# Dividing the attention output of a head pair instead of the probabilities, and scattering queue entries in four parts

## The edit

The probabilities stay unscaled. The row sums of a pair's four units are collected and inverted at once; GpSimd spreads the inverses over 128 columns, TensorE transposes them (four 128x128 transposes for each pair), ScalarE copies them out of PSUM, and VectorE multiplies the pair's output with them. The low part of the output is then computed by GpSimd. The scatter of the queue entries is issued in four parts, one for each of four pairs, and its end is waited for in the next batch. The core of the diff:

```diff
@@ -847,14 +847,18 @@
         part = sb("a_part", [P, 2, 2, D])
         ao = sb("a_ao", [P, NB, D])
         nmax = sb("a_nmax", [P, P_RING, 2])
-        den = sb("a_den", [P, P_RING, 2])
-        rden = sb("a_rden", [P, P_RING, 2])
+        den = sb("a_den", [P, 2, NB, 2])
+        rden = sb("a_rden", [P, 2, NB, 2])
+        rden_wide = sb("a_rden_wide", [P, NB, P])
+        over_den = sb("a_over_den", [P, 2, 2 * P])
+        o_sb = sb("a_o", [P, 2, N])
         entry8 = sb("a_entry8", [P, TOP_K, NB, 3], I32)
         slot8 = sb("a_slot8", [P, TOP_K, NB], I32)
         s_ps = cx.enter_context(nc.psum_tensor("a_s_ps", [P, S_RING, 2, N], F32))
         pt_ps = cx.enter_context(nc.psum_tensor("a_pt_ps", [P, 2, N], F32))
         ot_ps = cx.enter_context(nc.psum_tensor("a_ot_ps", [P, N], F32))
         pj_ps = cx.enter_context(nc.psum_tensor("a_pj_ps", [P, N], F32))
+        over_ps = pt_ps[:, :, 2 * P:N]
 
         turnstile = sem("a_turnstile")
@@ -874,7 +878,10 @@
         exp_done = sem("a_exp_done")
         den_step = sem("a_den_step")
         rden_ready = sem("a_rden_ready")
-        normed = sem("a_normed")
+        rden_wide_ready = sem("a_rden_wide_ready")
+        over_done = sem("a_over_done")
+        over_ready = sem("a_over_ready")
+        olo_done = sem("a_olo_done")
         pt_done = sem("a_pt_done")
         pt_evac = sem("a_pt_evac")
         part_added = sem("a_part_added")
@@ -982,10 +989,19 @@
                     last = nc.tensor.matmul(s_ps[:, u % S_RING, h, :], lhsT, k_st[:, p % 2, h, 1, :], start=False, stop=True)
                 last.then_inc(s_done, 1)
+            def spread(b, p):
+                pe.wait_ge(rden_wide_ready, b * PAIRS + (p + 1))
+                pe.wait_ge(pt_evac, b * UNITS + (NB * (p + 1) + (2 if has_pair(b, p + 1) else 1)))
+                for n in range(NB):
+                    last = nc.tensor.transpose(over_ps[:, n // 2, (n % 2) * P:(n % 2 + 1) * P], rden_wide[:, n, :], env.ident[:])
+                last.then_inc(over_done, 1)
             def turn(b, u):
                 qb = u % NB
-                pe.wait_ge(normed, b * UNITS + (u + 1))
+                p = u // NB
+                pe.wait_ge(exp_done, b * UNITS + (u + 1))
                 pe.wait_ge(pt_evac, b * UNITS + (u + 1))
                 for h in range(2):
                     for k in range(qb + 1):
@@ -1011,7 +1027,7 @@
             def out_project(b, g, half, used):
                 pe.wait_ge(pj_evac, used)
-                pe.wait_ge(ot_evac, b * PAIRS + (2 * g + 3))
+                pe.wait_ge(olo_done, b * PAIRS + (2 * g + 2))
                 passes = [(r, o, w) for r in (2 * g, 2 * g + 1) for o, w in ((o_hi, wo_hi), (o_hi, wo_lo), (o_lo, wo_hi))]
                 for j in range(2):
                     t = 2 * half + j
@@ -1034,6 +1050,8 @@
                     p, qb = divmod(u, NB)
                     if has_unit(b, u + S_RING):
                         scores(b, u + S_RING)
+                    if qb == 2 and has_pair(b, p - 1):
+                        spread(b, p - 1)
                     if has_unit(b, u - 1):
                         turn(b, u - 1)
                     if has_piece(b, u):
@@ -1081,26 +1099,27 @@
                 diagonal = s_ps[:, u % S_RING, :, qb * P:(qb + 1) * P]
                 nc.vector.tensor_tensor(diagonal, diagonal, env.causal[:], ALU.add).then_inc(masked, 1)
-            def add_eps(b, u):
-                dve.wait_ge(exp_done, b * UNITS + (u + 1))
-                d = den[:, u % P_RING, :]
+            def add_eps(b, p):
+                dve.wait_ge(exp_done, b * UNITS + NB * (p + 1))
+                d = den[:, p % 2]
                 nc.vector.tensor_scalar(d, d, SOFTMAX_EPS, None, ALU.add).then_inc(den_step, 1)
-            def invert(b, u):
-                dve.wait_ge(den_step, b * UNITS + (u + 1))
-                nc.vector.reciprocal(rden[:, u % P_RING, :], den[:, u % P_RING, :]).then_inc(rden_ready, 1)
-
-            def normalise(b, u):
-                dve.wait_ge(rden_ready, b * UNITS + (u + 1))
-                for h in range(2):
-                    pr = probs[:, u % P_RING, h, 0:(u % NB + 1) * P]
-                    last = nc.vector.tensor_scalar(pr, pr, rden[:, u % P_RING, h:h + 1], None, ALU.mult)
-                last.then_inc(normed, 1)
-
-            def output_low(b, p):
-                dve.wait_ge(ohi_done, b * PAIRS + (p + 1))
-                nc.vector.tensor_tensor(o_lo[:, p % 4, :], ot_ps[:], o_hi[:, p % 4, :].bitcast(F32),
-                                        ALU.subtract).then_inc(ot_evac, 1)
+            def invert(b, p):
+                dve.wait_ge(den_step, b * PAIRS + (p + 1))
+                if has_pair(b, p - 2):
+                    dve.wait_ge(rden_wide_ready, b * PAIRS + (p - 1))
+                nc.vector.reciprocal(rden[:, p % 2], den[:, p % 2]).then_inc(rden_ready, 1)
+            def output(b, p):
+                dve.wait_ge(ot_done, b * PAIRS + (p + 3))
+                dve.wait_ge(over_ready, b * PAIRS + (p + 1))
+                if has_pair(b, p - 2):
+                    dve.wait_ge(olo_done, b * PAIRS + (p - 1))
+                nc.vector.tensor_tensor(o_sb[:, p % 2], ot_ps[:], over_den[:].rearrange("p h q -> p (h q)"),
+                                        ALU.mult).then_inc(ot_evac, 1)
             def weights_low(n):
                 hi, lo = splits[n]
@@ -1119,28 +1138,24 @@
                     mask(0, 0)
             maxima(0, 1)
             mask(0, 1)
-            for step in (add_eps, invert, normalise):
-                step(0, 0)
             def batch(b, steps):
                 for u in range(steps):
                     p, qb = divmod(u, NB)
-                    scored, summed = has_unit(b, u + S_RING), has_unit(b, u + 1)
+                    scored, summed = has_unit(b, u + S_RING), qb == 2 and has_pair(b, p)
                     if scored:
                         maxima(b, u + S_RING)
                     if summed:
-                        add_eps(b, u + 1)
+                        add_eps(b, p)
                     if scored:
                         mask(b, u + S_RING)
                     if summed:
-                        invert(b, u + 1)
+                        invert(b, p)
                     if has_piece(b, u):
                         low(piece_at(u), highs_before(b, u))
-                    if summed:
-                        normalise(b, u + 1)
-                    if qb == 3 and has_pair(b, p - 1):
-                        output_low(b, p - 1)
+                    if qb == 2 and has_pair(b, p - 1):
+                        output(b, p - 1)
                     if u == UNITS - 2 * NB and has_unit(b, UNITS):
                         split_x(b + 2)
@@ -1177,10 +1192,13 @@
             def exps(b, u):
                 act.wait_ge(masked, b * UNITS + (u + 1))
                 act.wait_ge(pt_done, b * UNITS + (u + 1))
-                n = (u % NB + 1) * P
+                p, qb = divmod(u, NB)
+                n = (qb + 1) * P
+                if qb == 0 and has_pair(b, p - 2):
+                    act.wait_ge(rden_ready, b * PAIRS + (p - 1))
                 for h in range(2):
                     last = nc.scalar.activation(probs[:, u % P_RING, h, 0:n], s_ps[:, u % S_RING, h, 0:n], ACT.Exp,
-                                                bias=nmax[:, u % P_RING, h:h + 1], accum_out=den[:, u % P_RING, h:h + 1])
+                                                bias=nmax[:, u % P_RING, h:h + 1], accum_out=den[:, p % 2, qb, h:h + 1])
                 last.then_inc(exp_done, 1)
             def turned(b, u):
@@ -1191,11 +1209,19 @@
                 src = pt_ps[:, :, 0:(qb + 1) * P].rearrange("p h (k q) -> p h k q", q=P)
                 nc.scalar.copy(pT[p % 2][:, :, 0:qb + 1, qb * P:(qb + 1) * P], src).then_inc(pt_evac, 1)
+            def over_out(b, p):
+                act.wait_ge(over_done, b * PAIRS + (p + 1))
+                if has_pair(b, p + 1):
+                    act.wait_ge(pt_done, b * UNITS + (NB * (p + 1) + 2 + P_RING))
+                act.wait_ge(ot_evac, b * PAIRS + (p + 1))
+                nc.scalar.copy(over_den[:], over_ps).then_inc(over_ready, 1)
             def output_high(b, p):
-                act.wait_ge(ot_done, b * PAIRS + (p + 3))
+                act.wait_ge(ot_evac, b * PAIRS + (p + 2))
                 if has_pair(b, p - 4):
                     act.wait_ge(pj_done, uses_before(b, 2 * NB * (p // 2) + 2))
-                nc.scalar.copy(o_hi[:, p % 4, :], ot_ps[:]).then_inc(ohi_done, 1)
+                nc.scalar.copy(o_hi[:, p % 4, :], o_sb[:, p % 2]).then_inc(ohi_done, 1)
             def weights_high(n):
                 act.wait_ge(w_in[n], 16)
@@ -1217,6 +1243,8 @@
             def batch(b, steps):
                 for u in range(steps):
                     p, qb = divmod(u, NB)
+                    if qb == 2 and has_pair(b, p - 1):
+                        over_out(b, p - 1)
                     if has_unit(b, u - 1):
```

(46 more changed lines are left out.)

## The computation

```python
s = jnp.einsum('bhid,bhjd->bhij', q * scale, k)
gm = jax.lax.stop_gradient(jnp.max(s, axis=-1, keepdims=True))
causal_mask = jnp.triu(jnp.ones((N, N), bool), 1)
p = jnp.where(causal_mask, 0.0, jnp.exp(s - gm))
num = jnp.einsum('bhij,bhjd->bhid', p, v)
out = num / (jnp.sum(p, axis=-1, keepdims=True) + EPS)
...
return out @ Wo + bo
```

## Where the time went without the edit

| | |
|---|---|
| time, median of 3 runs | 3047.97 us (3047.25 to 3051.15) |
| span of the profiled execution | 3044.2 us |
| TensorE matmul busy | 2825.1 us, 93% |
| VectorE busy | 2072.7 us, 68% |
| ScalarE busy | 1682.7 us, 55% |
| GpSimd busy | 550.5 us, 18% |
| granted TensorE clock | 0.98 of full speed from 1000 to 1100 us, 1.00 from 1500 to 1600 us |

### Its profile

The page is one execution under the profiler, slowest core; times in us unless marked ns, Lnnn a source line. Parts: engine busy times, 40 slices in busy tenths (PEclk is TensorE's granted clock), DMA queues, the critical chain, the costliest instruction groups (busy, mean ns, idle before and its releaser), DMA issues. The chain is left out here.

```text
span 3044.2 us, 52504 instructions
## 1 busy us (share of the span) xinstructions
PE 2825.1 (93%) x17305; PEld 2318.3 (76%) x17305; DVE 2072.7 (68%) x4604; ACT 1682.7 (55%) x3921; POOL 550.5 (18%) x456
## 2 busy tenths in 40 slices
PE   6999999969999999999999999999999999789998
PEld 5888888856777777777777777777777777589997
DVE  6555555457877777787877777777777787554442
ACT  3444444336666666666666666666666666554442
POOL 3211122020102021010110111202101021223332
PEclk9999999989999999999999999999999999999999
DMA  4212222044544445454454454545445444443431
GB/s 158 69 69 76 71 79 71 29 109 99 114 103 111 111 110 118 108 112 108 109 114 107 110 113 103 116 111 110 111 103 114 108 110 109 103 117 72 111 71 20
DMA packets 162830, 301.87 MB, mean 99 GB/s; under 512 B 31279, under 2 KB 86848, under 8 KB 162702
## 3 DMA queue, kind: packets, MB, share of 16 engines
q1 hardware_dynamic: 141422, 281.62, 36.3%
q0 software_dynamic: 21280, 18.89, 4.3%
HBM read 60.23 MB, written 39.06 MB: 33 GB/s over the span
## 5 line engine op out<-in xcount | busy, mean ns | idle before, releaser
L1074 DVE TENSOR_REDUCE a_nmax<-a_s_ps 128x2 f32<-128x1024 f32 x512 | 623.0, 1217 | 220.8 <-PE a_s_ps L982 201.6
L1182 ACT ACTIVATE a_probs<-a_s_ps,a_nmax 128x128 f32<-128x128 f32 (+3 forms) x1024 | 529.6, 525 | 163.0 <-DVE a_s_ps L1082 150.9
L981 PE MATMUL a_s_ps<-a_k_stack,a_q_stack 128*128 128x512 f32 x1024 | 430.4, 420 | 135.6 <-DMA a_k_stack<-a_k_halves 103.6
L1097 DVE TENSOR_SCALAR a_probs<-a_probs,a_rden 128x128 f32<-128x128 f32 (+3 forms) x1024 | 407.4, 440 | 9.2
L982 PE MATMUL a_s_ps<-a_k_stack,a_q_stack 128*128 128x512 f32 x1024 | 404.8, 395 | 0.0
L981 PEld LDWEIGHTS a_s_ps<-a_k_stack,a_q_stack 128*128 128x128 f32 x1024 | 193.7, 189 | 268.2 <-DMA a_k_stack<-a_k_halves 103.5
L1269 POOL TENSOR_TENSOR a_ao<-a_ao,a_part 128x512 f32<-128x512 f32 x96 | 127.5, 1328 | 1333.9 <-ACT a_part L1166 1333.9
L992 PE MATMUL a_pt_ps<-ident,a_probs 128*128 128x128 f32 x2560 | 364.5, 273 | 3.0 <-ACT a_pT L1192 2.9
L992 PEld LDWEIGHTS a_pt_ps<-ident,a_probs 128*128 128x128 f32 x2560 | 311.3, 141 | 73.5 <-issue 4.7
L1192 ACT COPY a_pT<-a_pt_ps 128x256 f32<-128x256 f32 (+3 forms) x256 | 177.4, 693 | 201.8 <-PE a_pt_ps L992 201.8
L960 PE MATMUL a_pj_ps<-a_x_hi,a_w_hi 128*128 128x512 f32 x512 | 226.9, 443 | 14.6 <-DVE a_x_lo L1056 10.2
(11 more groups left out here) (163 smaller groups left out, 6730.5 us busy)
## 6 DMA issues: line engine op xcount, KB each, us to landing
a_k_stack<-a_k_halves SPq DMA_DIRECT2D x512, 256.0 KB
a_q_stack<-a_q_halves SPq DMA_DIRECT2D x512, 128.0 KB
pT<-in_L_ffn_W SPq DMA_DIRECT2D x14, 1024.0 KB, 6.5
n_x<-in_L_attn_x SPq DMA_DIRECT2D x16, 512.0 KB, 6.4
n_base<-in_L_attn_x SPq DMA_DIRECT2D x16, 512.0 KB, 4.3
xnT_dram<-n_xnT SPq DMA_DIRECT2D x16, 512.0 KB, 5.5
h_dram<-n_h SPq DMA_DIRECT2D x16, 512.0 KB, 5.1
out<-n_base SPq DMA_DIRECT2D x16, 512.0 KB, 2.9
```

Of the source, the lines that this page charges most:

```text
L981: nc.tensor.matmul(s_ps[:, u % S_RING, h, :], lhsT, k_st[:, p % 2, h, 0, :], start=True, stop=False)
L1074: nc.vector.tensor_reduce(nmax[:, u % P_RING, :], s_ps[:, u % S_RING], AX_X, ALU.max, negate=True)\
L1097: last = nc.vector.tensor_scalar(pr, pr, rden[:, u % P_RING, h:h + 1], None, ALU.mult)
L1182: last = nc.scalar.activation(probs[:, u % P_RING, h, 0:n], s_ps[:, u % S_RING, h, 0:n], ACT.Exp, bias=nmax[:, u % P_RING, h:h + 1], accum ...
```

## Measured

The kernel now needs 1.2% more time.

The changed kernel takes 3083.82 us (median of 4 runs, 3080.87 to 3089.85), the kernel before 3047.84 us beside it. The ratio is 1.0119, with a 95% interval of 1.0105 to 1.0133: about 36 us slower.

A forecast was written before the change was run, and what follows sets the result against it. The prediction took TensorE to set the pace and summed 3048 us + 49 for the transposes - 10 for relief from a lighter VectorE = 3087 us, range 3050 to 3112, with chance 0.80 of slower.

The forecast's parts named there:

- TensorE bounds the stage, and the scaling on VectorE is off the path: In attention: TensorE busy 93.55 us of 100, VectorE 77.02; removing 407.4 us of scaling frees little, transposes idle only 3.0 us.
- The price of the transposes: Four added TensorE transposes in each of 128 head pairs: 0.095 us each, 0.38 per pair, plus 49 us.
- The wait for the copies into k_stack: Before a pair's scores, 103.6 us idle: transposes issued after those scores lengthen the pair, and the wait stays.
- Relief from a lighter VectorE: Other 32 us of TensorE idle before the scores, mainly waits for exponentials: a lighter VectorE takes back 10 us.
- The rival that would have made the kernel faster: Copies into k_stack land earlier: half of 104 us and the 32 us go, about 3013 us; chance of faster 0.13.
- ScalarE's additional copy, GpSimd's two operations and the scatter in four parts: Per pair, one 128x512 ScalarE copy and two GpSimd operations have room, counted nothing; the scatter stays on GpSimd, gives nothing.

## Afterwards

### Why the prediction was right

The main cause of the outcome is four more 128x128 transposes for each head pair on the engine that sets the pace. With them taken out of the changed kernel it took 3031.4 us instead of 3083.8; added alone to the kernel before they cost 63 us, 3112.8 against 3049.4.

**TensorE bounds the stage, and the scaling on VectorE is off the path.** Right as to its work. With the scaling cut to one column of 128, 233 us of VectorE's work gone but its instructions kept, the kernel took 3047.2 us against 3046.5.

**The price of the transposes: 0.095 us each, 0.38 for each pair, 49 us in all.** Right in kind and a little small. The prediction divided the time of six transposes by six, but what counts is what one more adds. In the timeline of the kernel before, groups of two, four, six and eight take 0.14, 0.35, 0.57 and 0.79 us from their start to that of the next work, so each further one adds 0.11 us and four add 0.43. For four and for eight:

```profile
1510.69 0.60 PE L992 MATMUL a_pt_ps<-ident,a_probs 128*128 128x128 f32 x4
1511.04 0.48 PE L960 MATMUL a_pj_ps<-a_x_hi,a_w_hi 128*128 128x512 f32 x1
...
1517.42 1.03 PE L992 MATMUL a_pt_ps<-ident,a_probs 128*128 128x128 f32 x8
1518.21 0.36 PE L968 MATMUL a_pj_ps<-a_w_hi,a_x_hi 128*128 128x256 f32 x1
```

In the changed kernel it was 0.43 us: a pair grew from 15.23 to 15.66 us, and that is 55 us over 128 pairs.

**The wait for the copies into k_stack (the stack of k that the scores of a new pair read) cannot swallow them, because they come after the scores that end it.** Right, and the point on which the sign hangs. The way from the k projection to those scores stayed at 8.3 us, and the wait went from 103.6 to 110.0 us. The same transposes issued one step earlier, inside that stretch, took the kernel to 3028.4 us, 55 us less than the changed kernel and 0.9929 of the kernel before (interval 0.9913 to 0.9946).

**Relief from a lighter VectorE: 10 us of the other 32 us of idle time before the scores.** Right in place, too small, and with the wrong reason. Those waits were at the head of each batch, where VectorE started up to 3.3 us late after the branch of the batch loop. Removing the scaling alone gave 28 us; removing its work and keeping its instructions gave none. So what helped was a shorter instruction stream, not less work. With the full stream a queue for instructions moved 65 packets of 8 KB over the 13 returns of the loop, one of them within each first standstill; with the scaling removed it moved 2, and the standstills were gone. The Trainium skill, page "Runtime: NRT & Kernel Launch", section "Instruction fetch mechanics", says that a taken branch whose target lies outside the fetched window stalls the engine until that page of the program is there. The 1.4 us of standstill behind the loop's branch with a packet of instructions in it, which both go away with fewer instructions, agree with it.

**The rival that would have made the kernel faster, copies that land earlier once VectorE is lighter.** It did not happen: without any scaling TensorE waited 119.1 us for k_stack, not less than 103.6.

**ScalarE's additional copy, GpSimd's two operations and the scatter in four parts, all counted as nothing.** Right within the pairs: the changed kernel without its transposes took 1902.9 us over them, the kernel before without its scaling 1901.7. The scatter in four parts alone took 3042.3 us against 3046.5. Wrong at one place, the next.

**Left out of the sum: the end of attention.** With the low part of the output on GpSimd, TensorE waits once for 7.6 us at the end; from the last scores behind a k_stack wait to the first matmul of the routed experts it takes 56.2 us (2655.75 to 2711.98) instead of 47.0 (2626.12 to 2673.10), 9 us more.

The sum that the traces give: from the scores at 702 us to the last that wait for k_stack, 1954.1 us instead of 1924.1, plus 30, and plus 9 at the end: 39 of the 39.8 us between the two profiled executions. Inside the 30, 126 pairs pay 0.43 us each, 54 us; some 24 us came back at the batch heads: from the first scores of one batch to those twelve batches later it took 1489.0 us before (921.62 to 2410.60) and 1508.3 after (926.87 to 2435.15), 1.6 us for each batch, where eight pairs with transposes alone make 3.4. The direction and its main cause were forecast for the right reason. That 3087 us came within 3 us of 3084 was luck: the price was 6 us too small and 9 us at the end were missing, and a relief 14 us larger, for a reason that the forecast did not have, made up for both.

### What to carry to other kernels

Work moved off an engine that nobody waits for gains nothing, however much it is; work put on the engine that sets the pace costs its full time unless it stands inside a wait of that engine which the work does not lengthen. Find such a wait in the timeline, see which instructions lie between its cause and its end, and put additional work there: here one step in the order of issue was worth 55 us and turned a loss into a gain. When idle time says that an engine waited for nothing, look whether it follows a loop's branch and whether packets of instructions lie there in the DMA view, and count instructions rather than microseconds. And take the price of one more instruction from two groups of different size, not from one group divided by its number.

### What the runs showed of the hardware

**A batch head can cost TensorE its clock.** The windows view of the kernel before, TensorE alone, behind an idle time of 2.49 us before the scores at 1913.29 (length, busy us, granted clock, DMA share, GB/s):

```profile
1909.00:1911.00 2.00, 1.80 (x10) 1.00 1.00 229
1911.00:1913.00 2.00, 0.00 (x0) 1.00 0.65 223
1913.00:1915.00 2.00, 1.71 (x9) 0.94 0.01 2
1915.00:1917.00 2.00, 2.00 (x6) 0.50 0.00 0
1917.00:1919.00 2.00, 2.00 (x12) 0.70 0.00 0
1919.00:1921.00 2.00, 2.00 (x14) 1.00 0.41 95
```

The clock falls from 2.4 to 1.2 GHz and comes back within 6 us. In this trace it fell so at five batch heads, behind idle times of 2.44, 2.45, 1.81, 2.49 and 2.45 us, and not at others with 2.68, 2.31 and 2.44 us: the length of the gap alone does not tell. In the trace of the kernel before with four unused transposes in each pair, a pair with a fall took 17.20 us (1441.16 to 1458.36) instead of 15.66, so one fall costs about 1.5 us there, the longer wait that followed included. By windows of 10 us from 700 to 2650 us, it fell in 6 places in the kernel before, in 2 in the changed one and in 8 in the kernel with the unused transposes: some 6 us of what came back is this. With the scaling removed it fell behind none of the batch heads.

**The mean duration of a matmul is not its price.** The new transposes, in the lines view of the changed kernel (busy us, mean ns | idle us before):

```profile
L997 PE MATMUL a_pt_ps<-ident,a_rden_wide 128*128 128x128 f32 x512 | 77.1, 273 | 0.0
```

Their mean is 273 ns and 512 of them would make 140 us, but they overlap: on the path four take 0.43 us, 55 us in all. The Trainium skill, page "TensorE: Matmul & The Clock Gate", section "Part 4: PE-mode transpose", gives about 275 ns for a 128x128 bf16 transpose inside a kernel; the recorded 273 ns agrees for float32 here, but start to next start, by which time is paid, is 0.11 us.
